# A four-layer graph network on one core: marks by scalar_tensor_tensor, 98 strips, counts beside attention, an eight-quad last pass, and gates joined with normalisation

**Trace summary.** One profiled execution on the slowest core, in us unless ns is written; L12 is line 12 of the kernel. 1 busy time (PEld: TensorE's weight loads), 2 busy tenths in 40 slices (PEclk: granted clock), 3 DMA queues, 4 the chain that ended last, 5 costly groups with the idle time before them and its releaser, 6 DMA issues. The chain is left out here.

```text
span 6893.1 us, 100366 instructions
## 1 busy us (share of the span) xinstructions
PE 5394.2 (78%) x30959; PEld 3794.2 (55%) x30960; DVE 3120.0 (45%) x7323; ACT 1808.8 (26%) x4354; POOL 2446.6 (35%) x2472
## 2 busy tenths in 40 slices
PE   2557767777777777777798999999999997777776
PEld 1435556666665666666544444444444443676766
DVE  6889976666664666666565212112112114111111
ACT  2019974434443444444202001001001013000000
POOL 0000007777773777777100000000000000777775
PEclk7669999999999999999899999999999998555555
DMA  2019984444443444444481653553553543222222
GB/s 77 1 65 329 328 269 132 124 121 123 122 122 82 128 122 121 122 123 121 127 305 68 227 191 134 191 192 133 192 193 132 193 139 158 53 53 53 53 53 49
DMA packets 418896, 950.97 MB, mean 138 GB/s; under 512 B 61906, under 2 KB 274311, under 8 KB 408583
## 3 DMA queue, kind: packets, MB, share of 16 engines
q1 hardware_dynamic: 314502, 681.10, 29.5%
q0 software_dynamic: 104192, 267.02, 14.6%
HBM read 741.69 MB, written 206.20 MB: 138 GB/s over the span
## 5 line engine op out<-in xcount | busy, mean ns | idle before, releaser
L1665 POOL DMA_INDIRECT ring<-rows,stage x1632 | 1674.3, 1026 | 1143.8 <-ACT stage L1711 647.2
L1555 POOL DMA_INDIRECT ring<-rows,stage x808 | 762.7, 944 | 2782.5 <-ACT stage L1539 2536.6
L1276 PE MATMUL ps<-strip,trans_part 128*128 128x512 f16 (+1 forms) x8400 | 1650.6, 358 | 22.4 <-DVE trans_part L1207 22.4
L1736 PE MATMUL ps<-here,spread 128*128 x3264 | 935.5, 410 | 600.0 <-DVE spread L1676 279.8
L1276 PEld LDWEIGHTS ps<-strip,trans_part 128*128 128x128 bf16 x8400 | 781.3, 98 | 944.5 <-issue 77.2
L1736 PEld LDWEIGHTS ps<-here,spread 128*128 128x128 f32 x3264 | 563.5, 192 | 710.9 <-issue 666.5
L1695 DVE TENSOR_TENSOR ring<-ring,ps 128x512 f32<-128x512 f32 x816 | 561.5, 688 | 742.1 <-PE ps L1736 467.3
L1593 PE MATMUL ps<-ring,mark 128*128 128x128 f32 x1616 | 628.0, 493 | 289.4 <-DMA ring<-rows,stage 289.4
L1754 PE MATMUL ps<-ring,mark 128*128 128x128 f32 x3264 | 691.8, 300 | 0.0
L1203 DVE TENSOR_TENSOR trans<-ps,be 128x512 f32<-128x512 f32 x100 | 69.2, 692 | 1253.4 <-PE ps L1268 1253.4
L1593 PEld LDWEIGHTS ps<-ring,mark 128*128 128x128 f32 x1616 | 431.7, 327 | 306.0 <-issue 306.0
(11 more groups left out here) (314 smaller groups left out, 5496.1 us busy)
## 6 DMA issues: line engine op xcount, KB each, us to landing
strip<-adj SPq DMA_DIRECT2D x400, 800.0 KB, 4.3
adj<-piece SPq DMA_DIRECT2D x125, 640.0 KB, 4.0
locs<-loc_rows SPq DMA_DIRECT2D x420, 128.0 KB, 3.1
ahead<-ahead_piece SPq DMA_DIRECT2D x125, 320.0 KB, 4.1
back<-back_piece SPq DMA_DIRECT2D x125, 320.0 KB, 4.6
sheet<-ahead SPq DMA_DIRECT2D x25, 1600.0 KB, 8.3
sheet<-back SPq DMA_DIRECT2D x25, 1600.0 KB, 7.7
ring<-rows,stage POOLq DMA_INDIRECT x2440
```

What stands on the lines that cost most here:

```text
L1276: last = eng.matmul(k.ps[:, b, 0:cols], part[:, (step * NW + w) % TABLES, m, t * D:(t + 1) * D], strip[:, at % RING, c0:c0 + cols], start= ...
L1555: eng.indirect_dma_start(ring[:, t, :], None, rows, bass.IndirectOffsetOnAxis(stage[:, t:t + 1], 0)).then_inc(s_full[q], 16)
L1665: eng.indirect_dma_start(ring[:, t, :], None, rows, bass.IndirectOffsetOnAxis(stage[:, t:t + 1], 0)).then_inc(s_full[q], 16)
L1736: last = eng.matmul(hid[:, j, :], spread[:, q, t * P:(t + 1) * P], here[:, bass.ds(cols[t] * 2, W2)], start=True, stop=True)
```

**Starting point.**

| what | value |
|---|---|
| median of 3 runs | 6869.46 us (6854.09 to 6885.29) |
| the profiled execution | 6894.91 us, of which the span is 6893.1 us |
| instructions | 100366 |
| PE busy | 5394.2 us (78% of the span) |
| DVE busy | 3120.0 us (45%) |
| POOL busy | 2446.6 us (35%) |
| ACT busy | 1808.8 us (26%) |

**Task.**

```python
# layer 0, twice: attention messages
e = concat(h[src], h[dst]); m = relu(e@mW1+mb1)@mW2+mb2; att = sigmoid(relu(e@aW1+ab1)@aW2+ab2)
agg = segment_sum(m*att, dst); h = mlp(concat(h, agg)) + h + relu(mean(x)@glb_W+glb_b)
# layer 1: weighted means of neighbours in both directions, then one GRU-like gate
n1 = wmean(h[src], w, dst); n2 = wmean(h[dst], w, src); gi = concat(n1@W1.T, n2@W2.T)@w_ih.T + b_ih
r, z = sigmoid(...); n = tanh(i_n + r*h_n); out = n + z*(h - n)
# layer 2, four steps: per edge type a transform, summed at dst, then a GRU
a = segment_sum((h@W_edge[type] + b_edge[type])[src], dst); h = gru(a, h)
# layer 3: 16 relations, mean over the incoming edges, plus a self loop
agg = segment_sum((x@W[type])[src] / max(deg[dst], 1), dst); out = agg + x@self_loop
```

**Patch.**

1. Both marks (attention L1687, last pass L1566) are made by `scalar_tensor_tensor` with an addition of 0.0 in front of the comparison.
2. Strips 100 to 98: the last window has only 53 nodes, so two of its edge types share a strip, 64 rows each. Its table row comes from a copy (`twice`) of the 64 nodes in both halves. The last bank is 104 columns wide in `gated_steps`.
3. The in-degree is counted in the attention pass: a column of ones beside the attention weight, a product two columns wide, where-table columns two apart, two columns copied at the end.
4. `last_pass` takes the place of `edge_pass`, `accumulated` and the final block: a ring of 8 quads; no count products; the self-loop product and its addition to x ahead of the quads; at the end 25 scalar_tensor_tensor out of PSUM, with a DMA for each bank. `close_banks` is gone everywhere, and `open_banks` multiplies zeros in bf16.
5. `Norm` does the normalisation within the gates' blocks of layer 1 and of the last step of layer 2, bank by bank. In layer 1 (`mean_gates`) the output weights are folded with the gates' weights, and the scale is applied to the sums. The separate blocks are gone.

```diff
@@ attention_pass and last_pass, vector
-                eng.tensor_tensor(mark[:, q, :, :], k.tile_no[:, 0:P].unsqueeze(1).to_broadcast([P, QUAD, P]),
-                                  words[:, bass.ds(at, QUAD), loc].unsqueeze(2).to_broadcast([P, QUAD, P]),
-                                  ALU.is_equal).then_inc(s_mark, 1)
+                eng.scalar_tensor_tensor(mark[:, q, :, :], k.tile_no[:, 0:P].unsqueeze(1).to_broadcast([P, QUAD, P]), 0.0,
+                                         words[:, bass.ds(at, QUAD), D_LOC].unsqueeze(2).to_broadcast([P, QUAD, P]),
+                                         ALU.add, ALU.is_equal).then_inc(s_mark, 1)
@@ attention_pass, tensor
-                        done = eng.matmul(k.psf[:, bass.ds(scalar[j], 1)], mark[:, q, j, :],
-                                          att[:, q * QUAD + j:q * QUAD + j + 1], start=False, stop=False,
+                        done = eng.matmul(k.psf[:, bass.ds(scalar[j], 2)], mark[:, q, j, :],
+                                          att[:, q * QUAD + j, :], start=False, stop=False,
                                           skip_group_check=True)
...
-            close_banks(k, eng)
@@ last_pass, vector
+            c.step(eng.tensor_scalar(k.deg[:, :], k.deg[:, :], 1.0, None, ALU.max))
+            c.step(eng.reciprocal(k.deg[:, :], k.deg[:, :]))
+            for b, c0, n, w0, wn in banks():
+                x = k.x[:, w0:w0 + wn, :]
+                eng.wait_ge(s_mm, b + 1)
+                eng.tensor_tensor(x, x, k.ps[:, FREE, 0:n].rearrange("p (w d) -> p w d", d=D), ALU.add).then_inc(s_x, 1)
             every(eng, quad)
+            eng.wait_ge(s_done, RING + NQUADS)
+            eng.wait_ge(s_x, NB)
+            for b, c0, n, w0, wn in banks():
+                for j in range(wn):
+                    x = k.x[:, w0 + j, :]
+                    last = eng.scalar_tensor_tensor(x, k.ps[:, b, j * P:(j + 1) * P], k.deg[:, w0 + j:w0 + j + 1], x,
+                                                    ALU.mult, ALU.add)
+                last.then_inc(s_x, 1)
@@ Norm
+    def centre(self, eng, c, b, bank):
+        _, _, n, w0, wn = self.every[b]
+        x, h, m = self.k.x[:, w0:w0 + wn, :], self.k.h[:, w0:w0 + wn, :], self.mean[:, w0:w0 + wn]
+        eng.wait_ge(self.s_back, b + 1)
+        eng.tensor_tensor(x, x, self.k.ps[:, bank, 0:n].rearrange("p (w d) -> p w d", d=D), ALU.add).then_inc(self.s_taken, 1)
+        eng.wait_ge(self.s_taken, b + 1)
+        c.step(eng.tensor_reduce(m, x, AX.X, ALU.add))
+        eng.scalar_tensor_tensor(h, m.unsqueeze(2).to_broadcast([P, wn, D]), -1.0 / D, x, ALU.mult, ALU.add).then_inc(self.s_centred, 1)
@@ mean_gates, vector
+            for b, c0, n, _, _ in every:
+                p = b % 2
+                eng.wait_ge(s_rz, 2 * b + 2)
+                eng.wait_ge(s_pe, 3 * b + 3)
+                c.step(eng.scalar_tensor_tensor(t[:, p, 0:n], k.ps[:, H(b), 0:n], g.bh[:, 2:3], r[:, p, 0:n], ALU.add, ALU.mult))
+                eng.tensor_tensor(t[:, p, 0:n], t[:, p, 0:n], k.ps[:, I(b), 0:n], ALU.add).then_inc(s_pre, 1)
+                if b + 1 < NB:
+                    scaled(b + 1)
+                eng.wait_ge(s_n, b + 1)
...
+                if b + 2 < NB:
+                    diagonals(b + 2)
+                if b:
+                    norm.centre(eng, c, b - 1, I(b - 1))
+            norm.centre(eng, c, NB - 1, I(NB - 1))
+            norm.finish_vector(eng)
@@ gated_steps, tensor
                     eng.matmul(bank(H), g.hh[:, 2 * D:3 * D], k.hT[:, c0:c0 + n], start=True, stop=True).then_inc(s_pe, 1)
+                    if step == STEPS - 1 and b:
+                        eng.wait_ge(s_new, step * NB + b)
+                        norm.turn_back(eng, b - 1, back(b - 1))
```

More of the change, by code:

```diff
@@ L18 @@
 QUAD = 4
-NQ = 4
-NQ0 = 6
 ROUND = 48
@@ L1155, in gated_steps @@
     STEPS, RING, TABLES, PARTS, TAB = 4, 8, 2, 3, NB
-    last_b, wide = NB - 1, NP - (NB - 1) * BANK
-    every = list(banks())
+    last_b, wide = NB - 1, MORE
+    every = [(b, c0, min(n, wide) if b == last_b else n, w0, wn) for b, c0, n, w0, wn in banks()]
+    ends = lambda s: s // NW * STRIPS + min((s % NW + 1) * T4, STRIPS)
     order = [0, last_b] + list(range(1, last_b))
@@ L1557, in _ @@
             every(eng, quad)
-            for q in range(NQ):
+            for q in range(RING):
                 eng.wait_ge(s_full[q], (bodies + (q < rest)) * 16 * QUAD)
@@ L1577, in _ @@
         @block.tensor
         def _(eng):
-            per = 1 if weight is None else 2
-            eng.sem_inc(s_done, NQ)
+            eng.sem_inc(s_done, RING)
             open_banks(k, eng)
+            for b, c0, n, w0, wn in banks():
+                if b:
+                    eng.wait_ge(s_x, b)
+                for j in range(wn):
+                    last = eng.matmul(k.ps[:, FREE, j * P:(j + 1) * P], k.hT[:, c0 + j * P:c0 + (j + 1) * P], loop[:, :],
+                                      start=True, stop=True)
+                last.then_inc(s_mm, 1)
@@ L1602, in quad @@
+                cols, _ = tiles.load(i * RING + q)
+                eng.wait_ge(s_mark, i * RING + q + 1)
+                eng.wait_ge(s_full[q], i * (16 * QUAD) + 16 * QUAD)
+                for j in range(QUAD):
+                    last = eng.matmul(k.psf[:, bass.ds(cols[j], P)], mark[:, q, j, :], ring[:, q * QUAD + j, :], start=False,
+                                      stop=False, skip_group_check=True)
                 last.then_inc(s_done, 1)
             every(eng, quad)
-            close_banks(k, eng)
+        @block.sync
@@ L1605, in edge_pass, with _ @@
+        def _(eng):
+            for b, c0, n, w0, wn in banks():
+                eng.wait_ge(s_x, NB + b + 1)
+                if w0 + wn < NW:
+                    eng.dma_start(out[c0:c0 + n, :].rearrange("(w p) d -> p w d", p=P), k.x[:, w0:w0 + wn, :]).then_inc(s_out, 16)
+                else:
+                    eng.dma_start(out[c0:N, :], k.x[0:TAIL, w0, :]).then_inc(s_out, 16)
+            eng.wait_ge(s_out, 16 * NB)
     k.end_phase()
@@ L1771, in _, with accumulated @@
             body(bodies - 1, True)
-            close_banks(k, eng)
     k.end_phase()
-def accumulated(k, rows, column=None):
+def accumulated(k, rows, columns):
     s_a, s_v = k.sem("s_a"), k.sem("s_v")
@@ new lines, in scaled @@
+            def scaled(b):
+                _, c0, n, _, _ = every[b]
+                for m in range(2):
+                    if m == 1:
+                        eng.wait_ge(s_out, NB + b + 1)
+                    eng.wait_ge(s_scale, 2 * b + m + 1)
+                    eng.tensor_tensor(mix[m][:, c0:c0 + n], mix[m][:, c0:c0 + n], k.ps[:, WIDE(m), 0:n], ALU.mult).then_inc(s_mix, 1)
+            eng.wait_ge(s_used, LATE + 2)
+            diagonals(0)
+            scaled(0)
+            diagonals(1)
@@ L2100, in _ @@
             for m in range(2):
+                if m == 0:
+                    for j in range(2):
+                        eng.wait_ge(s_mm, j + 1)
+                        eng.activation(fold[:, j, :], k.ps[:, FREE, 0:3 * D], ACT.Copy).then_inc(s_row, 1)
                 for b, c0, cols, _, _ in every:
@@ L2237, in build @@
+    rows = k.nc.dram_tensor("rows3", [NP, T16, D], F32, kind="Internal").ap()
+    with ExitStack() as own:
+        relation_rows(k, own, k.rel.rearrange("p r d -> p (r d)"), rows)
+    with ExitStack() as own:
+        last_pass(k, own, rows.rearrange("n r d -> (n r) d"), k.loop, out)
 def build(nc, a, out):
```

436 lines of the change are left out of this document (230 added, 206 removed).

**Estimate beforehand.** PE was taken to bound layer 2's steps, POOL's gather issue attention and the last pass. Terms summed to -113, with +47 for the last pass -66: 6803 from the median 6869.5, likeliest 6800, range 6628 to 6850.

**After the run.** Change in run time: -1.3%.

The changed kernel takes 6789.91 us (median of 3 runs, 6782.05 to 6800.78), against 6869.46 (6854.09 to 6885.29): the ratio is 0.987, 95% interval 0.985 to 0.989. It is 80 us faster; 66 were forecast, and the time lies 10 us under the forecast 6800. In a second series the same kernel was at 0.9918 (0.9887 to 0.9949) of the kernel before, 48 us less (6845.8 against 6894.3). Why the two series differ is part of what follows.

The account below looks back on a forecast made before the run.

Parts of the forecast that it names:

- The marks by scalar_tensor_tensor, 0 in attention: Attention's new mark instruction holds POOL's gathers as tensor_tensor did: 0 us, bounds -130 and +50.
- the prediction's own sign of being wrong: Forecast is wrong if attention passes shorten by more than their closing products; a last-pass sign was given too.
- Rival A: The new mark doesn't hold POOL: attention loses 120 to 130 us, last pass nothing; 6631 us; chance 0.20.
- All 290 long gathers have a mark under way: Attention: each of 290 long gathers of 1632, mean 1.372 us, starts with an L1687 mark under way.
- The last pass, +47 for half of the quads: Last pass: marks start 0.07 us ahead of a gather; all 202 quads hit would cost 95, half taken, +47.
- Strips -33, narrower bank -4, copy +1: Layer 2's four steps: two strips fewer each -33.0 us, last bank of 104 columns -4, table-row copy +1.
- Closing products -14.4: Ends of both attention passes: closing products of 6.25 and 8.44 us go, saving 14.4.
- Layer 1's gates -27: Between layer 1's sums and layer 2: fused block takes 84 us in place of 111; bounds -12 and -38.
- Layer 2's last gates -9: End of layer 2: the 28.0 us block goes, +7 for DVE and a 12 us tail remain: -9 (0 to -15).
- DVE becomes the longer chain (6.4): Layer 2's last gates: DVE gets 2.05 us more per bank, 6.4 against about 5.4, costing +7.
- rival E: Fused stages fail, each bank waiting for the previous bank's engine: layers' terms 0 in place of -36; 6839; chance 0.06.
- The end -27: Last quad's first matmul to end of span: 13.5 us in place of 40.8, so -27 (-22 to -30).

Follow-up runs that it names:

- first profile: The changed kernel's profiled execution in its first series, its fastest one: span 6780.1 us, series median 6789.91 us.
- second profile: The changed kernel run and profiled once more, code unchanged: gathers 1681.9 us in attention, 809.9 in the last pass; median of that series 6845.8 us.
- the three edits: Changed kernel with attention's marks as four tensor_scalar, last pass's lane numbers in PSUM, layer 2's last-step ACT tanh and squares before next sigmoids: 6652.4 us, ratio 0.9665.

**Why the prediction was right.**

By its own steps:

- *The marks by scalar_tensor_tensor, 0 in attention.* Right in mechanism: the price of a meeting is the same with either instruction. But the prediction's own sign of being wrong came up: in the first profile attention is 61 us shorter, 47 more than the closing products were to give, and the gather's mean is 0.998 in place of 1.026. Rival A, which this would speak for, is excluded all the same by the prices and by tensor_tensor put back. What changed is the number of meetings: 288 marks held a gather over 1.1 us before, 171 in the first profile after, 298 in the second, whose attention is 12.8 us shorter. The seven other profiles with attention's marks of 512 columns have 166 to 215, and 1629 to 1650 us of gathers. What sets the number was not found. There is one profile of the kernel before, and so it is not shown whether the change lowers it or the executions of before vary as much.
- *All 290 long gathers have a mark under way.* 288 have; the other two (1.20 and 1.18 us) start behind `spread`, a tensor_scalar with one SBUF tensor, which the prediction took no account of as something that holds POOL.
- *The last pass, +47 for half of the quads.* Right: +47.3 in the second profile (102 meetings), +29.6 in the first (63): one gather in eight and one in thirteen, where one in four or eight was to be held. The place of the mark, 0.07 ahead of a gather, was worked out from four products in another block, and most marks now start between 0.25 ahead and 0.1 behind; the edge at which a mark loses, 0.03 to 0.045 ahead, cuts through the middle of them. The hold is confirmed at all distances, at 0.54 to 0.57 us.
- *Strips -33, narrower bank -4, copy +1.* Measured: -43 in the strips, +0.5 ahead of them. The two strips are as forecast; the narrow bank is -10, inside its bounds of 0 and -16, and I had taken -4.
- *Closing products -14.4.* Nothing contradicts it: attention's time less its gathers went from 690.7 to 674.5 and 670.3 us. It was not tested alone.
- *Layer 1's gates -27.* 84.2 us, as forecast. There ACT makes the sigmoids, the tanh and the squares of the bank before in turn, so that a tanh does not stand behind the next bank's sigmoids. The terms inside the 84 were not measured one by one.
- *Layer 2's last gates -9.* Wrong: +16.8. The step that failed is "DVE becomes the longer chain (6.4)": DVE is busy 39.6 of 88.3 us, and no engine is the bound. I added up work per engine, and did not follow the waits of one bank through three engines; rival E had named that (each bank waits for the engine of the bank before) with a chance of 0.06, and priced it at zero gain, where it was a loss.
- *The end -27.* -27.5.

So the forecast is right in its main mechanisms, and the nearness of 6790 to 6800 is in part luck. In the second profile the stages differ from before by -12.8 (attention), -27.3 (layer 1), -25.7 (layer 2), -2.2 (relation rows), +47.3 (last pass) and -27.6 (the end), with +1.4 ahead of them: -46.9 for the span (6893.1 to 6846.2). There every term is as forecast but layer 2, 19 us short of its -45: +26 by the gates, and -6 by the narrow bank. In the first series attention had fewer meetings, worth -47 in its profile, and the last pass 17 less than forecast; that gives the profile's -113, and a median 80 us lower. The forecast lies between the two series because of how many marks met a gather, which it did not foresee.

**What to carry to other kernels.**

Where POOL's DMA issue is the bound, look for long gathers with a DVE instruction of two SBUF inputs just ahead, and move one of its operands to PSUM: in the last pass that freed POOL of the marks completely (in attention it was not tried). Cutting it into narrow pieces with a per-partition scalar shortens the hold from 0.55 to 0.15 us, but tensor_scalar isn't free of it: a wide one holds for 0.35. Taking work off an engine that isn't the bound can still cost, since it moves other engines' instructions against the one that is. When two blocks are fused bank by bank, follow one bank through all engines in their program order before adding up each engine's work.

**What the runs showed of the hardware.**

A gather that POOL starts a little behind one of four DVE instructions goes on as if it had begun at a fixed time after that instruction's start. This time is 0.54 to 0.57 us for a mark of 512 columns with two SBUF inputs (0.69 long), by tensor_tensor or scalar_tensor_tensor alike; 0.16 for L1700 and its counterparts, 128 columns and two SBUF inputs (0.29 long); 0.35 for `spread`, a tensor_scalar of 512 columns with one SBUF tensor in bf16 (0.48 long); and 0.15 for the marks as tensor_scalar of 128 columns (0.28 long). An instruction with one of two inputs in PSUM held none: 194 marks, no gather over 0.956 us, and attention's addition, none over 0.963. Too close to the gather, the DVE instruction loses instead and gets longer: a mark that starts less than 0.03 us ahead (0.045 in the last pass) takes up to 0.77 us in place of 0.69, and `spread` less than 0.09 ahead takes up to 0.55 in place of 0.48. A hold can undo itself, where the held gather lies behind the one whose landing PE waits for. And the time of the changed kernel varied by 0.4% within one series (30 us of 6846); with the marks' long holds gone from all three passes, the five runs of the three edits agree within 0.05%.
